# The opening of a transformer kernel as one program over chunks of four tiles, with x in four transfers

## The diff under test

The three blocks become one, `stage_opening`. x arrives in four transfers of four tiles, each with a semaphore of its own, with the constants behind the first and the weights behind the second; masks and fixed rows follow. A class `Opening` gives the norm by chunks: statistics and scaling on VectorE, the root on GpSimd by a power (with the same one correction step as before) instead of a square root on ScalarE and a reciprocal on VectorE, transposes into two of the banks that the operands' transposes use, and copies on ScalarE. These pieces are set into the engines' programs of the rotary operands, whose own work is as before.

```diff
@@ stage_load, inverse_root and stage_norm go (they stand in full in the kernel before)
-def stage_load(core, loads):
...
-def inverse_root(dve, done, step, root_ready, var, eps, shifted, root, out, spare, scale=1.0):
...
-def stage_norm(core, src, eps, xT=None, token_major=None, affine=None, loads=(), meanwhile=None,
-               stats=None, begin=None):
...
+class Opening:
+    def __init__(self, core, ctx, xT):
+        self.core, self.xT = core, xT
+        self.landed = [core.counted(f"open_x_landed_{c}", 16) for c in range(CHUNKS)]
+        self.set = core.counted("open_constants_set", 1)
+        self.stats_ready = core.counted("open_stats_ready", CHUNKS)
+        self.moments_ready = core.counted("open_moments_ready", CHUNKS)
+        self.step = core.counted("open_root_step", 5 * CHUNKS)
+        self.rooted = core.counted("open_rooted", CHUNKS)
+        self.normed_ready = core.counted("open_normed_ready", CHUNKS)
+        self.turned = core.counted("open_turned", CHUNKS)
+        self.xT_ready = core.counted("open_xT_ready", CHUNKS)
+        self.own = core.sbuf(ctx, "open_stats", [P, TILES, 6])
+        self.moments = core.sbuf(ctx, "open_moments", [P, TILES, 2])
+        self.shifted, self.spare, self.rstd = (core.sbuf(ctx, name, [P, TILES])
+                                               for name in ("open_shifted", "open_spare", "open_rstd"))
+        self.normed = core.sbuf(ctx, "open_normed", [P, TILES, P])
+    def tiles(self, c):
+        return range(CHUNK * c, CHUNK * (c + 1))
+    def load(self, sp, source, c):
+        own = slice(CHUNK * c, CHUNK * (c + 1))
+        sp.dma_start(self.core.x[:, own, :], source[:, own, :]).then_inc(self.landed[c].sem, 16)
+    def constants(self, dve):
+        dve.memset(self.core.twos[:, :], 2.0)
+        dve.memset(self.core.minus_half[:, :], -0.5).then_inc(self.set.sem, 1)
+    def stats(self, dve, c):
+        dve.wait_ge(self.landed[c].sem, self.landed[c].at(16))
+        for t in self.tiles(c):
+            last = dve.bn_stats(self.own[:, t, :], self.core.x[:, t, :])
+        last.then_inc(self.stats_ready.sem, 1)
+        dve.wait_ge(self.stats_ready.sem, self.stats_ready.at(c + 1))
+        for t in self.tiles(c):
+            last = dve.bn_aggr(self.moments[:, t, :], self.own[:, t, :])
+        last.then_inc(self.moments_ready.sem, 1)
+    def root(self, pool, c):
+        own = slice(CHUNK * c, CHUNK * (c + 1))
+        shifted, spare, rstd = self.shifted[:, own], self.spare[:, own], self.rstd[:, own]
+        n = 5 * c
+        if c == 0:
+            pool.wait_ge(self.set.sem, self.set.at(1))
+        pool.wait_ge(self.moments_ready.sem, self.moments_ready.at(c + 1))
+        pool.tensor_scalar(shifted, self.moments[:, own, 1], 1.0, 1e-5, ALU.mult, ALU.add).then_inc(self.step.sem, 1)
+        pool.wait_ge(self.step.sem, self.step.at(n + 1))
+        pool.tensor_tensor(rstd, shifted, self.core.minus_half[:, 0:CHUNK], ALU.pow).then_inc(self.step.sem, 1)
+        pool.wait_ge(self.step.sem, self.step.at(n + 2))
+        pool.tensor_tensor(spare, rstd, rstd, ALU.mult).then_inc(self.step.sem, 1)
+        pool.wait_ge(self.step.sem, self.step.at(n + 3))
+        pool.tensor_tensor(spare, spare, shifted, ALU.mult).then_inc(self.step.sem, 1)
+        pool.wait_ge(self.step.sem, self.step.at(n + 4))
+        pool.tensor_scalar(spare, spare, -0.5, 1.5, ALU.mult, ALU.add).then_inc(self.step.sem, 1)
+        pool.wait_ge(self.step.sem, self.step.at(n + 5))
+        pool.tensor_tensor(rstd, rstd, spare, ALU.mult).then_inc(self.rooted.sem, 1)
+    def scale(self, dve, c):
+        dve.wait_ge(self.moments_ready.sem, self.moments_ready.at(c + 1))
+        dve.wait_ge(self.rooted.sem, self.rooted.at(c + 1))
+        for t in self.tiles(c):
+            last = dve.tensor_scalar(self.normed[:, t, :], self.core.x[:, t, :], self.moments[:, t, 0:1],
+                                     self.rstd[:, t:t + 1], ALU.subtract, ALU.mult)
+        last.then_inc(self.normed_ready.sem, 1)
+    def turn(self, pe, banks, c):
+        pe.wait_ge(self.normed_ready.sem, self.normed_ready.at(c + 1))
+        if c >= 2:
+            pe.wait_ge(self.xT_ready.sem, self.xT_ready.at(c - 1))
+        for j, t in enumerate(self.tiles(c)):
+            last = pe.transpose(banks[:, 0, c % 2, j * P:(j + 1) * P], self.normed[:, t, :], self.core.ident)
+        last.then_inc(self.turned.sem, 1)
+    def copy(self, act, banks, c):
+        act.wait_ge(self.turned.sem, self.turned.at(c + 1))
+        act.copy(self.xT[:, c * CW:(c + 1) * CW], banks[:, 0, c % 2, :]).then_inc(self.xT_ready.sem, 1)
+    def wait_xT(self, pe, c):
+        pe.wait_ge(self.xT_ready.sem, self.xT_ready.at(c + 1))
@@ -324,7 +269,7 @@
             a += n
-def stage_rotary_operands(core, xT, weights, scale, stacks, v_tok):
+def stage_opening(core, x_view, const_in, w_in, masks_in, fixed_rows, xT, weights, scale, stacks, v_tok):
     nc = core.nc
@@ -370,6 +315,10 @@
         gain_shift = sb("gain_shift", [P, 2])
         turned_ps = core.psum(ctx, "turned_ps", [P, 2, 2, CW], F32)
         proj_ps = core.psum(ctx, "proj_ps", [P, 2, CHUNK, 2 * P], F32)
+        norm = Opening(core, ctx, xT)
+        const_landed = core.counted("open_const_landed", 16)
+        weights_landed = core.counted("open_weights_landed", 16)
+        masks_landed = core.counted("open_masks_landed", 48)
         block = ctx.enter_context(nc.Block())
         shape = [P, CHUNK, DH, HEADS]
@@ -392,6 +341,7 @@
         @block.tensor
         def _(pe):
             def project(c):
+                norm.wait_xT(pe, c)
                 if c >= 2:
                     pe.wait_ge(multiplied.sem, multiplied.at(c - 1))
                 for j in range(CHUNK):
@@ -402,6 +352,8 @@
                 last.then_inc(proj_ready.sem, 1)
             def turn(c):
+                if c == 0:
+                    norm.wait_xT(pe, CHUNKS - 1)
                 pe.wait_ge(q_added.sem, q_added.at(c + 1))
                 if c >= 2:
                     pe.wait_ge(high_ready.sem, high_ready.at(2 * (c - 1)))
@@ -415,8 +367,14 @@
                     last = pe.transpose(turned_ps[:, c % 2, 1, j * P:(j + 1) * P], k_tok[:, c % 2, j, :], core.ident)
                 last.then_inc(turned.sem, 1)
+            pe.wait_ge(const_landed.sem, const_landed.at(16))
+            norm.turn(pe, turned_ps, 0)
+            pe.wait_ge(weights_landed.sem, weights_landed.at(16))
             project(0)
+            norm.turn(pe, turned_ps, 1)
             project(1)
+            for c in (2, 3):
+                norm.turn(pe, turned_ps, c)
             pe.wait_ge(columns_turned.sem, columns_turned.at(1))
             for i in range(2):
@@ -429,6 +387,7 @@
         @block.vector
         def _(dve):
+            norm.constants(dve)
             dve.memset(v_tok[:, :, :, DH:DH + 1], 1.0).then_inc(ones_set.sem, 1)
             def multiply(c):
@@ -504,7 +463,16 @@
                 dve.tensor_tensor(rest[:, 1, :], full[:, c % 2, 1, :], parts[:, c % 2, place(1, 0), :],
                                   ALU.subtract).then_inc(k_rest_ready.sem, 1)
+            norm.stats(dve, 0)
+            norm.stats(dve, 1)
+            norm.scale(dve, 0)
+            norm.stats(dve, 2)
+            norm.scale(dve, 1)
+            norm.stats(dve, 3)
+            norm.scale(dve, 2)
+            dve.wait_ge(const_landed.sem, const_landed.at(16))
             multiply(0)
+            norm.scale(dve, 3)
             mean_of(0)
             center(0)
             for c in range(CHUNKS):
@@ -536,6 +504,8 @@
                 act.wait_ge(var_step.sem, var_step.at(ROOT_STEPS * c + 1))
                 act.activation(root[:, :], shifted[:, :], ACT.Sqrt).then_inc(root_ready.sem, 1)
+            for c in range(CHUNKS):
+                norm.copy(act, turned_ps, c)
             square_of(0)
             root_of(0)
@@ -584,10 +554,15 @@
                 pool.tensor_tensor(v_of_chunk(c).rearrange("p j h d -> p j d h"), features(gain_v[:, :, :]), shift,
                                    ALU.add).then_inc(v_ready.sem, 1)
+            for c in (0, 1):
+                norm.root(pool, c)
+            pool.wait_ge(weights_landed.sem, weights_landed.at(16))
             for i, name in enumerate(("ln_g", "ln_b")):
                 last = pool.tensor_copy(wide_rows[:, i, :].rearrange("p (d h) -> p d h", d=DH),
                                         field(weights, W_ROT, name)[:, :, None].to_broadcast([P, DH, HEADS]))
             last.then_inc(columns_turned.sem, 1)
+            for c in (2, 3):
+                norm.root(pool, c)
             add_q(0)
             for c in range(CHUNKS):
                 if c + 1 < CHUNKS:
@@ -605,6 +580,17 @@
         @block.sync
         def _(sp):
+            norm.load(sp, x_view, 0)
+            sp.dma_start(core.const[:, :], const_in).then_inc(const_landed.sem, 16)
+            norm.load(sp, x_view, 1)
+            sp.dma_start(weights[:, :], w_in).then_inc(weights_landed.sem, 16)
```

(19 more changed lines are left out.)

## The program it belongs to

```python
def _L0_attn_a_ref(x, Wq, Wkv, Wo, bo, ln_g, ln_b):    # H = 16 heads of DH = 8
    q = split_heads(x @ Wq.T)
    kv = split_heads(x @ Wkv.T)
    q = q * cos + _rotate_half(q) * sin
    kv = kv * cos + _rotate_half(kv) * sin
    lkv = _layernorm(kv, ln_g, ln_b)                   # over the 8 features of a head
    ...                                                # softmax(q @ lkv.T) @ lkv, masked
    return out_all @ Wo.T + bo

x = x + _L0_attn_a_ref(_layernorm(x, axis=-1), ...)    # the norm of x: over 128 features
x = x + _L0_ffn_ref(_layernorm(x, axis=-1), ...)
x = x + _L0_attn_b_ref(_layernorm(x, axis=-1), ...)
...                                                    # five more stages of this kind
```

## The kernel as it stood

| | |
|---|---|
| median of 3 runs | 1063.35 us (1061.42 to 1063.64) |
| the profiled execution, its own time | 1062.65 us |
| its span in the trace | 1060.9 us |
| TensorE (PE) busy | 928.6 us (88%) |
| VectorE (DVE) busy | 703.9 us (66%) |
| ScalarE (ACT) busy | 583.8 us (55%) |
| GpSimd (POOL) busy | 219.9 us (21%) |
| first instruction of the norm / of the projections | 8.31 us / 20.61 us |
| first instruction of the attention's scores | 76.17 us |

### Its profile

How to read it: one execution, slowest core, us unless ns; L and a number is a source line. 1 busy time by engine, 2 the same in 40 slices (tenths; PEclk the granted TensorE clock), 3 DMA queues, 4 the chain that set the end, 5 groups by cost and what they waited for, 6 DMA issues and landing times. The chain is left out here.

```text
span 1060.9 us, 18131 instructions
## 1 busy us (share of the span) xinstructions
PE 928.6 (88%) x6702; PEld 468.5 (44%) x6702; DVE 703.9 (66%) x1544; ACT 583.8 (55%) x1118; POOL 219.9 (21%) x490
## 2 busy tenths in 40 slices
PE   3516999999999999789999788994799999999898
PEld 2312333333327776456777444552333333334454
DVE  4968999998524655666565384445989999841542
ACT  1232678888765675233676433333368778883332
POOL 0550233222210103310001130013022322221100
PEclk9755899999988999899999899997589999998999
DMA  4141112100002000000000101005111110000000
GB/s 101 33 127 53 33 45 93 47 3 3 2 2 110 1 1 1 1 1 1 1 1 1 46 6 25 1 1 177 48 37 43 32 33 2 3 1 1 1 21 20
DMA packets 22288, 30.70 MB, mean 29 GB/s; under 512 B 5792, under 2 KB 14368, under 8 KB 21920
## 3 DMA queue, kind: packets, MB, share of 16 engines
q1 hardware_dynamic: 22200, 29.54, 9.5%
HBM read 21.79 MB, written 7.34 MB: 27 GB/s over the span
## 5 line engine op out<-in xcount | busy, mean ns | idle before, releaser
L1385 ACT ACTIVATE probs<-score_ps 128x512 f32<-128x512 f32 (+2 forms) x640 | 312.2, 570 | 113.7 <-PE score_ps L1239 111.5
L1312 DVE TENSOR_REDUCE negmax<-side_ps 128x2 f32<-128x1024 f32 (+3 forms) x256 | 285.9, 1168 | 26.8 <-PE side_ps L1204 26.3
L1239 PE MATMUL score_ps<-q_stack,k_stack 54*128 54x512 bf16 (+3 forms) x768 | 167.7, 348 | 5.9 <-ACT probs L1385 3.3
L1262 PE MATMUL sums_ps<-probs,v_tok 128*9 128x512 f32 (+3 forms) x1536 | 163.6, 504 | 1.2 <-ACT sums L1375 1.0
L1204 PE MATMUL side_ps<-k_stack,q_stack 54*128 54x512 bf16 (+3 forms) x768 | 138.0, 367 | 8.3 <-DVE negmax L1312 7.6
L1891 DVE SCALAR_TENSOR_TENSOR x<-banks,share,x 128x128 f32<-128x128 f32 x256 | 71.9, 343 | 76.2 <-PE banks L1842 75.4
L1842 PEld LDWEIGHTS banks<-w_moe,square 128*128 128x128 f32 x768 | 100.9, 192 | 47.0 <-issue 41.7
L1423 POOL TENSOR_SCALAR_AFFINE_SELECT probs<-probs 128x512 f32<-128x512 f32 (+1 forms) x120 | 77.7, 665 | 151.9 <-ACT probs L1385 143.7
L1842 PE MATMUL banks<-w_moe,square 128*128 128x128 f32 x768 | 102.0, 276 | 0.8 <-DVE x L1891 0.5
L1827 PE MATMUL banks<-xT_first,w_moe 128*128 128x512 f32 x192 | 100.7, 610 | 0.0
L1239 PEld LDWEIGHTS score_ps<-q_stack,k_stack 54*128 54x128 bf16 x768 | 54.2, 96 | 93.1 <-ACT probs L1385 70.6
(11 more groups left out here) (266 smaller groups left out, 1250.9 us busy)
## 6 DMA issues: line engine op xcount, KB each, us to landing
parts_rot<-parts SPq DMA_DIRECT2D x4, 768.0 KB, 3.7
q_stack<-rows SPq DMA_DIRECT2D x192, 2.0 KB
parts_ali<-parts SPq DMA_DIRECT2D x4, 768.0 KB, 3.8
w_pair<-w_pair SPq DMA_DIRECT2D x1, 2561.0 KB, 8.9
w_moe<-w_moe SPq DMA_DIRECT2D x1, 1540.0 KB, 6.6
q_stack<-parts_rot SPq DMA_DIRECT2D x16, 96.0 KB
k_stack<-parts_rot SPq DMA_DIRECT2D x16, 96.0 KB
q_stack<-parts_ali SPq DMA_DIRECT2D x16, 96.0 KB
```

The costliest lines, as they stand in the source:

```text
L1239: last = pe.matmul(score_slot(m)[:, at:at + b - a], k_stack[own(s), first + kt * P:first + (kt + 1) * P], q_stack[own(s), first + a:first ...
L1262: last = pe.matmul(sums_ps[j * SLOT:j * SLOT + DH + 1, a - half * CW:b - half * CW], v_tok[:, g * GROUP + j, kt, :], probs[:, (g * N + i) ...
L1312: last = dve.tensor_reduce(negmax[:, :, pair, first:first + step * (len(segments) - 1) + 1:step], bank[:, :, 0:len(segments) * n_keys * P] ...
L1385: act.activation(probs[:, u % PROBS_RING, j, 0:w], score_slot(m)[:, 0:w], ACT.Exp).then_inc(exp_done.sem, 1)
```

## Expected

A serial opening, then VectorE from its first rotary product, was taken to bind: first chunk 9.8 us earlier, less 1.05 for the last scaling and 0.3 for ScalarE's square, about 8.5 us saved, giving 1054.8 us, range 1051.5 to 1058.0.

## On the chip

Faster: a run takes 0.66% less time than it did.

| | before | after |
|---|---|---|
| median | 1063.28 us (5 runs, 1061.42 to 1063.64) | 1056.22 us (5 runs, 1053.14 to 1057.58) |
| ratio | | 0.9934, 95% interval 0.9915 to 0.9953 |
| profiled execution, its own time | 1062.65 us | 1055.29 us |
| its span | 1060.9 us | 1053.6 us |
| VectorE's first rotary product | 24.55 us | 14.98 us |

The change is faster by 7.1 us in the medians, and the trace has it wholly ahead of the attention: 7.64 us there, and 0.3 us the other way in the 985 us behind.

What follows compares the result with a forecast made beforehand.

Steps and rivals of the forecast that it cites:

- What binds: a serial opening, then VectorE: Opening: serial norm steps delay VectorE's first projected chunk to about 24.4 us; VectorE bounds everything from its first rotary product on.
- The first chunk of x lands at 4.5 us: Opening's loads: with the constants beside it, the first quarter of x was taken to land at 4.5 us.
- The root on GpSimd takes 2.3 us: First chunk's norm: one power of 1.0 us and five steps of 0.2, with gaps about 2.3, ending at 7.9 us.
- steps on GpSimd beside a busy VectorE: Opening: GpSimd's steps may be longer than their rows beside a busy VectorE, for up to 1 us of the spread.
- The projection takes 3.8 us: First chunk on TensorE: projection of 3.8 us after the copy at 10.8, ending at 14.6, 9.8 us before 24.4.
- The last scaling gives back 1.05 us: VectorE: the last chunk's scaling now stands between the first products and the mean, giving back 1.05 us.
- ScalarE's first square waits for the fourth copy, 0.3 us: ScalarE: first square waits for the fourth chunk's copy, for which TensorE must first end the second projection; 0.3 us given back.
- VectorE's other norm work fits into its wait: VectorE: its other norm work fits into its wait for the first projection, and later chunks' landings until about 9 us are met.
- All later stages follow unchanged: Behind the opening: all later stages follow unchanged, so about 8.5 us leave the span.
- The strongest way to the other side: Later work: TensorE clock granted 1.3% lower gives back 12 us on 928.6 us, ending at 1067; chance of slower 0.03.
- The block borders, the rival cause: Opening: rival in the experiments, that block borders, the wait for everything and later loads were the cost; border 4 us or more.

## Review

### Why the prediction was right, and which terms were off

The prediction was 1054.8 us with a range of 1051.5 to 1058.0; the kernel took 1056.22, 7.1 us less than before where 8.5 was forecast. In a second set of runs, on one chip, it took 1054.08 us against 1063.45 for the kernel before: 9.4 us less (ratio 0.9908, 0.9883 to 0.9932). The traces are steadier: the attention began 7.64 and 7.54 us earlier, so by them the forecast was about 0.9 us too high.

The main cause of the outcome is that VectorE, which bounds the opening from its first rotary product on, gets its first projected chunk 9.57 us earlier, at 14.98 us instead of 24.55, and that 7.64 of them reach the attention (68.52 us instead of 76.16). Two runs show it by undoing it. With x in one transfer again the first product came 3.81 us later, the attention 3.79 later, and the kernel took 1058.8 us (0.9972 of the kernel before; the changed kernel 0.9934). With the norm of all four chunks put ahead of the projections and products, still in one block, the first product came 6.84 us later, the attention 4.96 later, and the kernel took 1059.8 us (0.9981). These two overlap (both delay the same first chunk), so they don't add up to shares.

- **What binds: a serial opening, then VectorE.** Right. Every delay of the first product for which nothing was moved off VectorE's later path came out at the attention unchanged: 3.81 to 3.79 with one transfer, 3.11 to 3.05 with the root back on ScalarE and VectorE.
- **The first chunk of x lands at 4.5 us.** Its statistics began at 3.73 and ended at 5.02. The estimate let the constants share the time; they were issued 0.50 us behind the first quarter and did not hold it up that much. This early landing hid that the steps behind it were put too short: from the first statistics to the first product it took 11.25 us where 10.1 were forecast. That the two nearly cancelled was luck.
- **The root on GpSimd takes 2.3 us.** It took 2.40 (5.20 to 7.60), and scaling began at 7.71 where 7.9 was forecast; the copy ended at 10.68 where 10.8 was. That steps on GpSimd beside a busy VectorE might take up to 1 us longer did not happen in the norm: the power took 1.01 us beside VectorE as in the rows before.
- **The projection takes 3.8 us.** It took 4.04, and the product began 0.11 behind it. With that the first product stood 9.57 us earlier where 9.8 was forecast.
- **The last scaling gives back 1.05 us.** This term was mis-sized: it took 2.08 us. GpSimd's first sum of q runs from 17.48 to 18.80 us beside it, and one of the four instructions takes 1312 ns instead of about 340. With that sum held back until the scaling was done the scaling took 1.11 us and the attention began 1.08 us earlier. The Trainium skill, "SBUF — State Buffer", Who interferes with whom, says that a `tensor_scalar` of VectorE in a two-port mode contends with GpSimd and that "Whoever issues first gets the shared pair for the whole instruction"; the 1312 ns beside a sum of 1.32 us agree. GpSimd's power of 1.01 us does not: it ran from 7.96 us on beside four such scalings that took 1.12 us in all, and without GpSimd beside them four took 1.11.
- **ScalarE's first square waits for the fourth copy, 0.3 us.** This did not happen on VectorE's path: the square ended at 22.68 us, and VectorE's products of the second chunk, which stand ahead of the variance, at 24.34. Nor did it with the scaling at its short time: there the square started about 0.25 us late (0.98 us behind the start of k's centring instead of 0.73), but it ended at 21.98 us and those products at 23.38. The term should have been nothing. In sum 1.86 us were given back between first product and first variance (9.57 to 7.71) where 1.35 were forecast; with GpSimd's sum held back it was 0.91, and the attention began 8.62 us before that of the kernel before.
- **VectorE's other norm work fits into its wait.** Right, with 0.62 us left. Where the root stood on VectorE again, by chunks and with VectorE's order changed for it, it no longer did: no wait was left, the first product came at 18.09 us, and the kernel took 1057.7 us.
- **All later stages follow unchanged.** In the trace they took 985.1 us instead of 984.7. The strongest way to the other side, a clock lower by 1.3% in them, did not occur between these two (means of 0.918 and 0.916). Over the profiles of eight executions of the same later instructions this part took 980.6 to 988.4 us, with mean clocks of 0.908 to 0.920 over the whole executions, so its spread of 7.8 us is as large as the effect in one run.

The block borders, the rival cause, are the small part: with a border put back between norm and operands (and the norm not interleaved) the attention began 1.01 us later than without it. The border between loading and norm was not put back by itself; with x in one transfer and no border the statistics began 0.77 us before those of the kernel before, which puts it, with its wait for the constants, at about 0.8 us. The kernel with the border, four transfers, a chunked norm and GpSimd's root but no interleaving, began its attention 1.67 us before the kernel before and took 1061.2 us, ratio 0.9998 (0.9977 to 1.0018). So without the interleaving and with that border the other parts of the change bring less than the times can show.

### What to carry to other kernels

A stage that is split in chunks pays most where the next stage's first chunk is set in between (here 5.0 us of 7.6 were lost without that): follow the first chunk to the engine that binds, count from there what is put back behind it, and take the rest as a plain shift of the program. Moving small steps to an idle engine may lengthen the first chunk's chain (here a root took 2.4 us instead of 1.5) and still win, as long as it frees the engine that binds; here this was shown together with the order of VectorE's pieces, not by itself. Judge changes of 1 us in a kernel of 1060 us by where a fixed later instruction starts, which two profiles of the changed kernel gave at 68.52 and 68.62 us, and not by medians, which for it were 1056.2 and 1054.1 us.

### What the runs showed of the hardware

- One fp32 scaling of 128x128 on VectorE, 340 ns by the median, took 1312 ns while GpSimd summed two 128x512 tiles (1.32 us). Where VectorE's own sum had begun first, by 0.16 us, it kept its 0.68 us, and it was GpSimd's that grew, to 1.68 us. Where a product of GpSimd had begun first, by 0.06 us, VectorE's difference of the same size took 1.54 us instead of 0.69, in the kernel before as well (three of its four, by the median 1546 ns). So in these cases the one that began later paid. The second of them, in the kernel with GpSimd's first sum held back:

```profile
28.89 1.06 POOL L551 TENSOR_TENSOR gain_v<-k_tok,rot 128x512 f32<-128x512 f32 x1 [4.15 <-DVE k_tok L457]
28.95 1.54 DVE L432 TENSOR_TENSOR k_tok<-rotated,mean 128x512 f32<-128x512 f32 x1
```

- GpSimd's power on 128x4 took 1.01 us and ran from 7.96 us on beside four scalings of 1.12 us in all: it did not block them. Being busy at the same time on GpSimd is thus not enough for VectorE to be held.
- A block border within the opening cost 1.0 us at the attention; the last copy to xT ahead of it ended at 18.24 us and the projections began at 18.69, while without the border they had begun at 17.81, ahead of that copy (18.05).
